# A twelve-stage decoder on eight cores: Toeplitz matrices as the moving operand, and row fetches and an expert index at other places in the order

**Profiler page.** One profiled execution on the slowest core, in us unless ns is written; L12 is line 12 of the kernel. 1 busy time (PEld: TensorE's weight loads), 2 busy tenths in 40 slices (PEclk: granted clock), 3 DMA queues, 4 the chain that ended last, 5 costly groups with the idle time before them and its releaser, 6 DMA issues. The chain is left out here.

```text
span 2299.9 us, 34920 instructions; the slowest of 8 cores (2240.0 to 2299.9 us)
## 1 busy us (share of the span) xinstructions
PE 1541.1 (67%) x11980; PEld 1214.5 (53%) x11980; DVE 1370.7 (60%) x4717; ACT 729.1 (32%) x1895; POOL 808.3 (35%) x1117
## 2 busy tenths in 40 slices
PE   5989947777695763935538788774593125767668
PEld 4777734554484553922226666654592114646446
DVE  2577779999914644738963444446384964343342
ACT  2445533333303311623223333233370004322342
POOL 1699836666614423550121111111447510020200
PEclk9999956555657655977656777765795557878779
DMA  3000022200030044320002000009531001002000
GB/s 77 2 2 2 5 53 55 54 6 6 3 104 1 0 34 29 49 68 4 0 8 91 5 5 5 6 2 74 75 66 53 5 8 55 30 20 91 1 1 6
DMA packets 90240, 66.65 MB, mean 29 GB/s; under 512 B 28088, under 2 KB 84016, under 8 KB 89808
## 3 DMA queue, kind: packets, MB, share of 16 engines
q1 hardware_dynamic: 82016, 51.63, 12.4%
q0 software_dynamic: 5168, 11.91, 2.8%
q10 hardware_dynamic: 2880, 0.86, 0.2%
HBM read 52.55 MB, written 11.83 MB: 28 GB/s over the span
## 5 line engine op out<-in xcount | busy, mean ns | idle before, releaser
L439 POOL TENSOR_TENSOR L1x_ss<-L1x_ss,neghalf 128x2 f32<-128x2 f32 x32 | 22.6, 706 | 244.1 <-DVE L1x_ss L803 244.1
L3128 DVE MATCH_REPLACE8 topk_W<-topk_m,topk_W 128x120 f32<-128x120 f32 x384 | 98.4, 268 | 0.0
L1266 DVE TENSOR_REDUCE L0self_mpad<-L0self_bank 128x8 f32<-128x1024 f32 x64 | 75.4, 1219 | 30.4 <-PE L0self_bank L1095 30.4
L486 PE MATMUL L1x_bank<-L1x_q,L1x_k 32*120 32x128 f32 x1024 | 84.0, 313 | 0.0
L3125 DVE MAX8 topk_m<-topk_W 128x8 f32<-128x120 f32 x384 | 79.8, 271 | 0.0
L852 DVE COPY L1x_k<-L1x_bank 128x480 f32<-128x480 f32 x32 | 21.0, 657 | 98.0 <-PE L1x_bank L577 98.0
L1203 ACT ACTIVATE L0self_PT<-L0self_bank 128x1024 f32<-128x1024 f32 x64 | 65.5, 1024 | 42.7 <-PE L0self_bank L1110 42.7
L486 PEld LDWEIGHTS L1x_bank<-L1x_q,L1x_k 32*120 32x120 f32 x1024 | 70.5, 207 | 11.9 <-issue 7.6
L1110 PE MATMUL L0self_bank<-L0self_mT,L0self_sel 32*128 32x128 f32 x1024 | 75.9, 287 | 0.8 <-DVE L0self_mT L1281 0.4
L1110 PEld LDWEIGHTS L0self_bank<-L0self_mT,L0self_sel 32*128 32x128 f32 x1024 | 63.5, 190 | 14.2 <-DVE L0self_mT L1281 6.5
L3057 PE MATMUL topk_bank<-topk_wf,topk_cT 128*128 128x512 f32 x64 | 62.6, 1079 | 11.7 <-ACT topk_cT L3093 11.7
(11 more groups left out here) (839 smaller groups left out, 4953.5 us busy)
## 6 DMA issues: line engine op xcount, KB each, us to landing
toeplitz<-s4d_kernel SPq DMA_DIRECT2D x8, 1024.0 KB, 8.0
L2experts_table<-in_L_experts SPq DMA_DIRECT2D x8, 514.5 KB, 9.5
L3experts_table<-in_L_experts SPq DMA_DIRECT2D x8, 514.5 KB, 8.7
L0ffn_W<-in_L_experts_w SPq DMA_DIRECT2D x1, 4096.0 KB
L1ffn_W<-in_L_experts_w SPq DMA_DIRECT2D x1, 4096.0 KB
L0ffn_finished<-L0ffn_z SPq DMA_DIRECT2D x9, 256.0 KB
L1ffn_finished<-L1ffn_z SPq DMA_DIRECT2D x9, 256.0 KB
L0ffn_rows<-X SPq DMA_DIRECT2D x1, 2048.0 KB, 30.1
```

The costliest lines, as they stand in the source:

```text
L486: last = pe.matmul(scores[0:K, j, c * T:(c + 1) * T], k4[rows, c, :], q4[rows, c, :], start=True, stop=True)
L1266: dve.tensor_reduce(mpad[half][:, own, 0:4], scores[:, own, :].rearrange("t j (c k) -> t j c k", k=T), AX.X, ALU.max).then_inc(max_ready[h ...
L3128: dve.match_replace(W[:, h, :], m8[:, q, h, :], src[:, h, :], TAKEN).then_inc(R.taken, 1)
```

**Timings so far.**

| What | us |
|---|---|
| Time, median of 3 runs (2287.65 to 2297.78) | 2293.54 |
| The profiled execution's own time | 2301.59 |
| Span of its slowest core (the cores: 2240.0 to 2299.9) | 2299.9 |
| TensorE busy, 67% of the span | 1541.1 |
| VectorE busy, 60% | 1370.7 |
| GpSimd busy, 35% | 808.3 |
| ScalarE busy, 32% | 729.1 |

**Computes.**

```python
x = _layernorm(x + _L0_xattn_ref(x, ctx, ...))   # holds the convolution
x = _layernorm(x + _L0_ffn_ref(x, ...))          # one expert of 8 for each row
x = _layernorm(x + _L1_attn_ref(x, ...))         # wkv recurrence over positions
...
x = _layernorm(x + _L1_ffn_ref(x, ...))          # one expert of 8 for each row
x = _layernorm(x + _L2_attn_ref(x, ...))         # attention over the batches

def s4d(x, ...):                                 # in _L0_xattn_ref
    K = 2.0 * jnp.einsum('dn,dnl->dl', dC, powers).real
    y = jnp.fft.irfft(jnp.fft.rfft(x, n=n, axis=1) * jnp.fft.rfft(K, n=n).T[None], n=n, axis=1)[:, :L]
    return y + x * D_skip                        # a causal convolution of each channel d with K[d]

def _L0_ffn_ref(...):
    idx = jnp.argmax(gates, axis=1)
    scores = jnp.take_along_axis(gates, idx[:, None], axis=1)
    out = take_along_axis(y, idx)[0] * scores    # y: gelu(x @ w1[e] + b1[e]) @ w2[e] + b2[e]
```

**Change tried.** Four things change. In the convolution the 32 batches of a channel become the weights (32 columns) and the Toeplitz matrix moves; four channels go to four groups of 32 PSUM partitions, so the result has batches on the partitions; ScalarE reads it, TensorE transposes it back, and VectorE stores it. In both expert stages the list of sources is computed right after its matmul, ahead of the operations that choose the experts and copy their weights. In wkv two groups are fetched first, two more as groups are turned, and the others one by one behind the work on each group; in the attention over the batches two groups are fetched first and the others one group ahead of each group's products. In both of these the loads for the next stage wait for the first group's rows.

```diff
@@ batch_axis_attention
         def _(sp):
+            core.wait_rows(sp, 0)
             core.load_following(sp)
 
         def _(pool):
-            core.fetch_rows(pool, range(3 * GR))
+            core.fetch_rows(pool, range(2 * GR))
             pool.wait_ge(q_ready, 1)
             for g in range(B // GR):
+                core.fetch_rows(pool, range((g + 2) * GR, min(B, (g + 3) * GR)))
                 pool.wait_ge(kv_ready, g + 1)
                 for j in BY_POOL:
                     ...
-                core.fetch_rows(pool, range((g + 3) * GR, min(B, (g + 4) * GR)))
@@ sorted_experts, on VectorE
             for b in range(B):
                 dve.tensor_scalar(in_lane[:, b, :], lanes_b[:], lane[:, b:b + 1], None, ALU.is_equal).then_inc(R.in_lane_ready, 1)
-            dve.tensor_copy(core.place[:], pos[:]).then_inc(R.step, 1)
-            links[0] += 1
+            dve.wait_ge(R.index_psum, 1)
+            link(dve.tensor_scalar(found[:], sums[:, 0:BLOCKS], float(B), -float(B), ALU.mult, ALU.add))
+            link(dve.tensor_tensor(found[:], found[:], sums[:, BLOCKS:2 * BLOCKS], ALU.add))
+            dve.tensor_scalar(source[:], found[:], 0.0, None, ALU.max).then_inc(R.source_ready, 1)
 
             link(dve.tensor_tensor(past[:], numbers[:], ends[:].unsqueeze(1).to_broadcast([128, BLOCKS, E]), ALU.is_ge))
             ...
             for k in range(WL):
                 expert_weights(k)
-            dve.wait_ge(R.index_psum, 1)
-            link(dve.tensor_scalar(found[:], sums[:, 0:BLOCKS], float(B), -float(B), ALU.mult, ALU.add))
-            link(dve.tensor_tensor(found[:], found[:], sums[:, BLOCKS:2 * BLOCKS], ALU.add))
-            dve.tensor_scalar(source[:], found[:], 0.0, None, ALU.max).then_inc(R.source_ready, 1)
+            dve.tensor_copy(core.place[:], pos[:]).then_inc(R.step, 1)
+            links[0] += 1
+            dve.wait_ge(R.step, links[0])
@@ wkv_mix
         def _(sp):
+            core.wait_rows(sp, 0)
             core.load_following(sp)
 
         def _(pool):
             ...
-            core.fetch_rows(pool, range(B))
+            core.fetch_rows(pool, range(2 * GR))
+            if core.pending is not None:
+                for g in (2, 3):
+                    pool.wait_ge(S_.x_psum, g - 1)
+                    core.fetch_rows(pool, range(g * GR, (g + 1) * GR))
             for g in range(GROUPS):
                 ...
                 pool.tensor_scalar(shift[:, g, :], shift[:, g, :], -1.0, None, ALU.mult).then_inc(S_.shift_ready, 1)
+                core.fetch_rows(pool, range((g + 4) * GR, min(B, (g + 5) * GR)))
@@ s4d_convolve
-    CH = 512 // B
-    LANES4 = 4
-    ps = [s.psum(f"ps{k}", [T, CH, B]) for k in range(LANES4)]
+    CH = 16
+    CHUNKS = D // CH
+    BUF = 4
+    by_batch = s.lanes("by_batch", [128, CH // 4, T])
+    ps = [s.psum(f"ps{k}", [128, CH // 4, T]) for k in range(BUF)]
+    turned_ps = [s.psum(f"turned_ps{k}", [T, CH // 4, 4, B]) for k in range(BUF)]
     ...
         def _(pe):
-            for c in range(D // CH):
-                if c >= LANES4:
-
-                    pe.wait_ge(y_stored, c - LANES4 + 1)
-                for k in range(c * CH, (c + 1) * CH):
-                    last = pe.matmul(ps[c % LANES4][:, k % CH, :], toeplitz[:, k, :], Yd[:, k, :], start=True, stop=True)
+            def convolve(c):
+                if c >= BUF:
+
+                    pe.wait_ge(y_read, c - BUF + 1)
+                for i in range(CH):
+                    d = c * CH + i
+                    last = pe.matmul(ps[c % BUF][i % 4 * B:(i % 4 + 1) * B, i // 4, :], Yd[:, d, :], toeplitz[:, d, :], start=True, stop=True)
                 last.then_inc(y_psum, 1)
+
+            def turn(c):
+                pe.wait_ge(y_read, c + 1)
+                if c >= BUF:
+
+                    pe.wait_ge(y_stored, c - BUF + 1)
+                for i in range(CH // 4):
+                    last = pe.transpose(turned_ps[c % BUF][:, i].rearrange("t j b -> t (j b)"), by_batch[c % 2][:, i, :], core.ident[:])
+                last.then_inc(turned, 1)
+
+            for c in range(CHUNKS + 1):
+                if c < CHUNKS:
+                    convolve(c)
+                if c:
+                    turn(c - 1)
+
+        @block.scalar
+        def _(act):
+            for c in range(CHUNKS):
+                act.wait_ge(y_psum, c + 1)
+                if c >= 2:
+
+                    act.wait_ge(turned, c - 1)
+                act.activation(by_batch[c % 2][:], ps[c % BUF][:], ACT.Copy).then_inc(y_read, 1)
 
         @block.vector
         def _(dve):
-            for c in range(D // CH):
-                dve.wait_ge(y_psum, c + 1)
-                dve.tensor_copy(Yd[:, c * CH:(c + 1) * CH, :], ps[c % LANES4][:]).then_inc(y_stored, 1)
-            dve.wait_ge(y_stored, D // CH)
+            for c in range(CHUNKS):
+                dve.wait_ge(turned, c + 1)
+                dve.tensor_copy(Yd[:, c * CH:(c + 1) * CH, :], turned_ps[c % BUF][:].rearrange("t i j b -> t (i j) b")).then_inc(y_stored, 1)
+            dve.wait_ge(y_stored, CHUNKS)
```

More of the change, by code:

```diff
@@ L3317, in s4d_convolve @@
     s = Scope(nc, "conv")
-    CH = 512 // B
-    LANES4 = 4
-    ps = [s.psum(f"ps{k}", [T, CH, B]) for k in range(LANES4)]
-    y_psum, y_stored = s.sem("y_psum"), s.sem("y_stored")
+    CH = 16
[4 more added lines that the diff above has]
+    turned_ps = [s.psum(f"turned_ps{k}", [T, CH // 4, 4, B]) for k in range(BUF)]
+    y_psum, y_read, turned, y_stored = s.sem("y_psum"), s.sem("y_read"), s.sem("turned"), s.sem("y_stored")
     Yd = Y[:].rearrange("t b d -> t d b")
```

**Forecast.** In the convolution TensorE alone was taken to set the pace. Gains of 24 (convolution) + 3 (index) + 4 (wkv) - 1 (batch attention) = 30 us turn 2293.5 into 2263 us, range 2242 to 2282.

**Outcome.** The edit saved 2.7% of the run time.

| What | Before | After |
|---|---|---|
| Time, median (lowest to highest), 4 runs each, us | 2290.60 (2285.96 to 2297.78) | 2229.53 (2224.14 to 2237.86) |
| The profiled execution's own time | 2301.59 | 2227.74 |
| Span of its slowest core (the cores) | 2299.9 (2240.0 to 2299.9) | 2226.0 (2185.8 to 2226.0) |
| TensorE / VectorE / ScalarE / GpSimd busy | 1541.1 / 1370.7 / 729.1 / 808.3 | 1489.5 / 1369.7 / 736.8 / 815.5 |

The ratio after / before is 0.9734, with a 95% interval of 0.9692 to 0.9776: the change takes 61 us off.

What follows compares the result with a forecast made beforehand.

Steps and rivals of the forecast that it cites:

- The convolution was bound by TensorE's passes: Convolution: TensorE alone sets the pace, busy 54.79 of 56 us, while VectorE needs 7.43 us for its eight reads.
- the rival: Convolution: matmuls in four column groups run one after another, no less than 55 us; total about 2298 us; slower: 0.03.
- By the mean, 256 passes cost 20 us: Convolution: 256 passes cost 20 us, priced from this kernel's row-split quarter-array matmuls at 0.074 and 0.082 us a pass.
- 32 transposes at 0.28 us, 9 us: Convolution: the 32 new transposes add 9 us at 0.28 us each, as four take 1.12 us.
- The three terms of the convolution: Convolution: passes 20 us, transposes 9, last read, turn, copy and chunk starts about 3; 32 us for 56, 24 less.
- Index 3 us sooner in the first expert stage, nothing in the second: Expert stages: index up to 4 us sooner in the first, counted as 3; in the second the probabilities store ends the wait.
- the exception: First expert stage: the index gains up to 4 us unless the store of probabilities is what then ends last.
- Held-back loads in wkv, 4 us, and nothing else there: wkv, first group: holding back the next stage's loads frees about 4 us of 6.5 us between fourth fetch and turn.
- Attention over the batches, 0 to 1 us lost: Attention over the batches: order kept but for one group, fetched later; 0 to 1 us lost.

**Why the prediction was right in its direction and too small.**

The changed kernel takes 2229.5 us where the kernel before took 2290.6; 2263 us was forecast, with 2242 as the lower bound. Two causes make the gain, both shown by runs that did one part alone or undid it. The convolution takes 18.0 us where it took 56.8, on every core. And wkv's row fetches are no longer issued in a row: with the held-back loads, which are worth about 2.5 us, this takes 25 us off wkv on the four cores of the slower die. With wkv's old order of fetches and loads put back the kernel took 2262.5 us, beside 2232.7 for the changed kernel on the same chip, 30 us by medians and 22 by the mean span of those four cores. Of the 31 us by which the forecast gain of 30 fell short, about 15 were in the convolution and about 18 to 21 in wkv; the attention over the batches took 2 to 3 back.

**The convolution was bound by TensorE's passes: right.** It was busy 54.79 of 56 us, and the rival, that four column groups would run one after another at no less than the old 55 us, did not come: the passes took 10.8 us. Even where four matmuls in a row (eight passes) were made to go to the same group the passes took 21.9 us.

**"By the mean, 256 passes cost 20 us": mis-sized, 10.8 measured.** The price of 0.074 and 0.082 us a pass was that of matmuls that use a quarter of the array by rows and load the full 120 or 128 columns. These use a quarter by columns and load 32. A pass took 52 ns at about half clock and 39 ns at full clock; with four matmuls in a row to the same group it was 116 and 80 ns. So most of what the price missed is the overlap of neighbours on different column groups. The price was also a mean over both clocks and over the starts of bursts: within a burst the trace of before has two passes of those matmuls start 6 to 7 ns apart and the next two 213 ns after the first at a clock of 0.50, or 109 to 112 ns at 1.00, which is 107 and 55 ns a pass. The Trainium skill, "TensorEngine Tiling (Array Packing)", section When to Use Tiling, gives this very rewriting for a moving operand of 32 columns (swap the operands, then tile the columns by four); the trace agrees, with 54.8 us of passes down to 10.8. The Trainium skill, "TensorE: Matmul & The Clock Gate", Part 3, puts small matmuls that move 512 columns, in three distinct column groups, at 2.38 times the speed; with four groups and 128 columns moved, the passes here differ by 21.9 / 10.8 = 2.0 times between groups in turn and one group at a time.

**32 transposes at 0.28 us, 9 us: mis-sized, 5.3 measured.** The 0.28 came from wkv in the trace of before, four transposes in 1.12 us at a granted clock of 0.50; the next four of that stage, at 1.00, took 0.60 us. In the new convolution four take 0.66 us, since the granted clock of core 1 is 1.00 from 636.9 us on, before the first of them; the old convolution, with its 128-column loads one after another, was granted 0.50 (1.2 GHz, the lower of its two levels) to its end. So the price, taken from a stage at the lower level, was too high. The three terms of the convolution came to 18 us where 32 were forecast: 15 of the 31 us by which the forecast fell short.

**Index 3 us sooner in the first expert stage, nothing in the second: right.** 4.2 us were measured in the first. On the two chips of the later runs it was 1 to 3.5 us in the mean of the cores, as on some cores the store of probabilities then ended the wait, which the prediction had named as the exception. In the second stage that store ends the wait, as the trace of before showed: the list came 3.9 us sooner and the gather not at all.

**Held-back loads in wkv, 4 us, and nothing else there: this is the step that failed.** The 4 us came where they were read: from the fourth fetch's issue to the turn of the first group took 6.50 us before and 2.53 after. With the hold alone taken away wkv was 2.5 us longer. But the prediction read wkv's first group only, where VectorE waited 15.5 us, and put the spacing of the fetches at nothing without a reason; wkv gave 22 to 25 us on the four cores of the slower die, not 4. The waits in wkv on the slowest core of before show that VectorE has two long ones, not one, and that the second is the longer:

```profile
DVE wkv_pp L2498 <- ACT wkv_k L2447: 40.7, 2, 25.1
...
ACT wkv_xT L2437 <- remote: 11.2, 1, 11.2
...
ACT wkv_sr L2451 <- remote: 7.5, 1, 7.5
```

While GpSimd issues 32 indirect row fetches one behind another (39 us), TensorE's signals on the four cores of one die arrive late, by 17.8 us in the worst case that the trace of before dates, and VectorE stands still 25.1 us. With the fetches in a row put back, and the loads still held, wkv took 66.1 to 74.4 us on one die and 52.3 to 52.8 on the other, and the kernel 2261.7 us; with the fetches spaced and the loads not held it took 53.8 to 56.6 us on all cores, and the kernel 2242.6 us (by the mean span of the late die the two differ by 10 us, since two runs of the first ended on the other die). The slowest core of before sits on the late die, so what that die loses is lost at the end. It spent 78.0 us in wkv; the slowest core of after, on the die that is late in its profile, spends 52.8.

**Attention over the batches, 0 to 1 us lost: mis-sized, 3.3 lost.** With its old order put back it took 151.5 us, as before.

The sum as measured in the two profiles, from the late die of before (cores 4 to 7) to the late die of after (cores 0 to 3): 39 for the convolution, 4 for the index and 21 for wkv, less 3 for the attention and 3 by which the second expert stage is longer, makes 58 us. That is the fall of these cores' mean span (2279.8 to 2221.9), beside 61 by medians and 74 by the slowest cores (2299.9 to 2226.0). On the other die wkv gives only 6 us, and the mean span fell by 51 (2247.6 to 2196.6).

Open is why the signals come late. The traces date the increments but show nothing that holds them; neither why one die has it and the other not, nor which one it will be. In each of the eight executions that were profiled all waits of over 0.5 us that no instruction of the core explains are on the cores of one die: cores 0 to 3 in all four kernels on one chip, cores 4 to 7 in both on another, cores 4 to 7 in the first profile of before and 0 to 3 in that of after. That in wkv the late signals hang on the fetches being issued in a row is shown; by what way was not tried.

**What to carry to other kernels.**

Before pricing a stage by its first wait, list every wait of the engine that carries it, on the slowest core and on one of the other die: a wait of 25 us that only one die has, released by no instruction of the core, is a cost that a change in the order of GpSimd's indirect fetches may remove. A product that loads 128 columns to move 32 can gain twice by exchanging the operands, as this convolution did at half clock: once by the exchange itself (214 to 116 ns a pass), once more when neighbours go to different column groups (to 52 ns), so give neighbouring matmuls different groups. And price a pass by rows with the same split and clock, or else widen the range towards the better side.

**What the runs showed of the hardware that was not expected.**

Late signals come with bursts of indirect fetches, and on one die only: with 32 in a row, 1.22 us apart, wkv up to its first residual took 52 to 61 us on one die and 66 to 83 on the other in each of the four kernels that issue them so; with the work of the groups between them it took 51 to 57 us on all cores. They are left in other places. In the second expert stage of the changed kernel, where 16 gathers are issued in a row, VectorE waits 30 us for a signal that no instruction of the core explains, on cores 0 to 3 (core 1, waits):

```profile
DVE L1ffn_z L2264 <- remote: 30.3, 1, 30.3
```

The kernel before shows it too, with 31.3 us on core 4. In the first expert stage, where 17 gathers come in a row on core 1, VectorE has such waits of 10.6 to 11.7 us on the same four cores of the changed kernel and none on the others. The two stages took 166.7 and 151.9 us on cores 0 to 3, 155.5 and 140.6 on cores 4 to 7, so 11 us each may be left. That the gathers cause it, and what spacing them would give, was not tried.

On core 1 of the changed kernel the granted clock rose to 1.00 (2.4 GHz) at 637 us, during the first 64 passes of 128 columns, while it stayed at 0.50 through the old convolution's 256 passes of 32 columns, back to back for 55 us. Yet doubling the clock made a pass only 1.33 times as fast (52 to 39 ns), or 1.45 times where the groups were not taken in turn (116 to 80 ns).
